# State scan: the turn of v in two parts instead of three, and ScalarE's copies of v and y moved to other steps

**Profiler page.** How to read it: one execution, slowest core, us unless ns; L and a number is a source line. 1 busy time by engine, 2 the same in 40 slices (tenths; PEclk the granted TensorE clock), 3 DMA queues, 4 the chain that set the end, 5 groups by cost and what they waited for, 6 DMA issues and landing times. The chain is left out here.

```text
span 3269.4 us, 81072 instructions
## 1 busy us (share of the span) xinstructions
PE 2328.4 (71%) x35284; PEld 1365.6 (42%) x35284; DVE 2394.7 (73%) x1941; ACT 1624.9 (50%) x2709; POOL 1550.8 (47%) x653
## 2 busy tenths in 40 slices
PE   6764566666666666666676666676798599979588
PEld 3531344444344444344443434344434255545354
DVE  6669678787777777777777867687678777689740
ACT  1545567666666566666566666666323000065220
POOL 0235576666666666566656665656400000069200
PEclk9867688788888888888888888888989799989789
DMA  1266554443535353535344444434500553210351
GB/s 43 92 218 266 144 139 118 114 129 105 137 98 136 92 137 97 132 94 132 98 120 111 113 113 113 118 100 106 176 1 1 143 134 102 58 41 13 73 78 24
DMA packets 149635, 348.19 MB, mean 106 GB/s; under 512 B 47612, under 2 KB 56705, under 8 KB 144289
## 3 DMA queue, kind: packets, MB, share of 16 engines
q1 hardware_dynamic: 148192, 338.88, 38.1%
q10 hardware_dynamic: 1088, 4.13, 0.5%
HBM read 245.73 MB, written 57.29 MB: 93 GB/s over the span
## 5 line engine op out<-in xcount | busy, mean ns | idle before, releaser
L843 POOL TENSOR_TENSOR l0c_hc<-l0c_cb,l0c_h 128x1536 f32<-128x1536 f32 x288 | 995.4, 3456 | 698.2 <-DVE l0c_h L814 689.6
L873 ACT ACTIVATE ps<-l0c_dlt,l0b_na 128x512 f32<-128x512 f32 (+1 forms) x1152 | 626.1, 575 | 692.6 <-DVE l0c_h L814 690.3
L743 PE MATMUL ps<-l0c_img,l0c_vT 64*64 64x64 f32 x27648 | 625.0, 243 | 465.2 <-DVE l0c_r L796 404.2
L796 DVE SCALAR_TENSOR_TENSOR l0c_r<-l0c_r,ps 128x768 f32<-128x768 f32 x576 | 541.0, 939 | 458.2 <-PE ps L743 444.9
L743 PEld LDWEIGHTS ps<-l0c_img,l0c_vT 64*64 64x64 f32 x27648 | 545.6, 153 | 623.0 <-issue 587.5
L814 DVE TENSOR_TENSOR_SCAN l0c_h<-ps,l0c_last,l0c_r 128x768 f32<-128x768 f32 x384 | 695.0, 1810 | 0.6 <-ACT ps L873 0.6
L765 PE MATMUL ps<-l0c_hc,l0c_places 128*64 128x256 f32 (+1 forms) x2304 | 551.8, 609 | 86.8 <-ACT l_Z L866 58.7
L882 ACT ACTIVATE l0c_r<-l0c_S,l0c_floor,l0b_na 128x768 f32<-128x768 f32 x576 | 583.0, 1013 | 0.0
L814 DVE TENSOR_TENSOR_SCAN l0c_h<-ps,l0c_r 128x768 f32<-128x768 f32 x192 | 335.9, 1749 | 0.0
L1547 PE MATMUL ps<-l_prod,l_wa 128*96 128x384 f32 (+1 forms) x888 | 292.2, 493 | 25.8 <-DVE l_prod L1464 25.8
L765 PEld LDWEIGHTS ps<-l0c_hc,l0c_places 128*64 128x64 f32 x2304 | 165.9, 162 | 339.3 <-issue 225.8
(11 more groups left out here) (272 smaller groups left out, 2224.2 us busy)
## 6 DMA issues: line engine op xcount, KB each, us to landing
l0c_cb<-cf SPq DMA_DIRECT2D x768, 192.0 KB, 3.9
l0c_S<-S SPq DMA_DIRECT2D x72, 384.0 KB, 5.4
l0c_dlt<-dlt SPq DMA_DIRECT2D x72, 384.0 KB, 7.7
l_other<-l_p SPq DMA_DIRECT2D x22, 864.0 KB, 5.9
dlt<-l0s_dl SPq DMA_DIRECT2D x36, 384.0 KB, 2.3
v<-l0s_vv SPq DMA_DIRECT2D x36, 384.0 KB, 2.3
S<-l0s_So SPq DMA_DIRECT2D x36, 384.0 KB, 3.0
l0c_v<-v SPq DMA_DIRECT2D x36, 384.0 KB, 4.5
```

The costliest lines, as they stand in the source:

```text
L743: mm = pe.matmul(ps[64 * x:64 * x + 64, o:o + 64], vT[rows, u % 2, c, 64 * s:64 * s + 64], img[rows, q % NI, x, c, :], start=True, stop=True)
L796: dve.scalar_tensor_tensor(rj, rj, 1.0, blocks(j), ALU.add, ALU.mult).then_inc(s_r, 1)
L843: pool.tensor_tensor(hc[:, p % NHP, :, :], rows, h[:, p % NH, :, :], ALU.mult).then_inc(s_hc, 1)
L873: act.activation(da[e % 2][:, part], dlt[:, u % 2, s, part], ACT.Exp, scale=na[:, 0, column(e)]).then_inc(done, 1)
```

**Old kernel.**

| what | before |
|---|---|
| time, median of 3 runs | 3281.41 us (3272.95 to 3283.98) |
| time of the profiled execution, its span | 3271.26 us, 3269.4 us |
| busy share PE, DVE, ACT, POOL | 71%, 73%, 50%, 47% |
| scan stage, rough | from 340 to 2240 us of the span |
| granted TensorE clock from 400 to 2240 us | 0.83 of full speed |
| scan on VectorE (L814), mean of one | 1.81 us with a carried start, 1.75 us without |
| `b_r` on VectorE (L796), mean of one | 0.94 us |
| copy of y on ScalarE (L866), the one at 1000.94 us | 0.79 us |
| copy of a part of v on ScalarE (L889), median of 108 | 0.362 us |

**Task.**

```
h_n[i] = exp(A_n * dlt[i]) * h_n[i-1] + (b factor of n)[i] * v[i] * B_n[i]
y[i]   = sum over n of C_n[i] * h_n[i]
```

**Modification.** v of a unit is turned in two parts, of four chunks of 128 pixels and of two, instead of three parts of two. The turns stand at steps 5 and 9 of TensorE's loop instead of 5, 7 and 9. ScalarE's copies of the parts stand at 9 and 13 of its loop instead of 11, 13 and 15, and its copy of y at 8 instead of 10. The copies are also moved from behind the decays of a pass of the loop to the place between its shared part (of step e) and the own part of step e + 1.

```diff
-        TURN, EMPTY, STORE = (5, 7, 9), (11, 13, 15), LAG + 6
+        TURN, EMPTY, STORE = (5, 9), (LAG + 5, LAG + 9), LAG + 4
...
-                    sp.wait_ge(s_turn, 3 * u)
+                    sp.wait_ge(s_turn, 2 * u)
...
-                pe.wait_ge(s_vt, 3 * u + 3)
+                pe.wait_ge(s_vt, 2 * u + 2)
...
-                    pe.wait_ge(s_vt, 3 * u + part)
-                for c in range(2):
+                    pe.wait_ge(s_vt, 2 * u + part)
+                for c in range(2 if part else 4):
                     for x in range(2):
                         mm = pe.matmul(ps[64 * x:64 * x + 64, PV + 128 * c:PV + 128 * c + 128],
-                                       halves(v[:, :])[:, x, 2 * part + c, :], ident[:, :], start=True, stop=True)
+                                       halves(v[:, :])[:, x, 4 * part + c, :], ident[:, :], start=True, stop=True)
...
-                act.wait_ge(s_turn, 3 * u + part + 1)
+                act.wait_ge(s_turn, 2 * u + part + 1)
                 if u >= 2 and part == 0:
                     act.wait_ge(s_vb, (u - 1) * N)
-                act.activation(vT[:, u % 2, 2 * part:2 * part + 2, :].rearrange("p c x -> p (c x)"), ps[:, PV:PV + 256],
+                lo, hi = (4, 6) if part else (0, 4)
+                act.activation(vT[:, u % 2, lo:hi, :].rearrange("p c x -> p (c x)"), ps[:, PV:PV + 128 * (hi - lo)],
                                ACT.Copy).then_inc(s_vt, 1)
...
                     decay(e, shared_part(e), s_shared)
+                    if n == STORE and 0 < u < U:
+                        store(u - 1)
+                    if n in EMPTY and u + 1 < U:
+                        empty(u + 1, EMPTY.index(n))
                     if e + 1 < J:
...
                         decay(e + 1, own_part(e + 1), s_own)
                     if e and e % 2 == 0:
                         carry(e // 2 - 1)
-                if n in EMPTY and u + 1 < U:
+                elif n in EMPTY and u + 1 < U:
                     empty(u + 1, EMPTY.index(n))
-                if n == STORE and 0 < u < U:
-                    store(u - 1)
```

More of the change, by code:

```diff
@@ L772, in _ @@
             pe.wait_ge(s_places, 16)
-            for part in range(3):
+            for part in range(2):
                 turn(0, part)
```

**Effect.** Change in run time: -9.4%.

The kernel after took 2966.49 us (median of 4 runs, 2958.19 to 2979.02) against 3277.18 us before: a ratio of 0.9057, 95% interval 0.9015 to 0.9099. Of the two profiled executions, 3269.4 us of span became 2961.2 us, 308.2 us less. From the first to the last `b_r` it was 349.6 to 2296.8 us before and 343.1 to 1987.9 us after, 302.4 us less: the gain lies in the scan stage.

What follows compares the result with a forecast made beforehand. A ring of VectorE and TensorE, running at VectorE's 2.58 us a step when undisturbed, was taken as the bound. Waits of 10.4 us less 1.4 added give 9.0 us in 35 units, 315 us: 2970 us, range 2920 to 3050.

Steps and rivals of the forecast that it cites:

- VectorE's idle time ahead of its multiply (`b_r`) in steps 8, 10 and 12: Scan: VectorE's waits for TensorE of 4.74, 3.76 and 1.93 us, 10.4 a unit, 365 us in 35 units, all go.
- step 8 is held twice: Step 8, 4.74 us: TensorE held by the y sum awaiting ScalarE's store, then by part 1's turn awaiting part 0's copy.
- TensorE runs its work in order: Scan: TensorE takes work in order, so a held y sum or turn stops the next product; no separate size.
- step 12 merely pays for the low clock: Step 12: its 1.93 us wait a unit pays for the clock that fell during the earlier waits, and goes.
- the long first turn would cost 1.0 us a unit: First turn, twice as long: adds 0.5 us at full clock, perhaps 3 at the low one; 1.0 taken.
- the copies between the parts of a decay would hold the scan for 0.4 us a unit: ScalarE's copies between a decay's parts: may hold the scan for 0.4 us, an estimate.
- one hand-over less is part of the gain: Turns of v: the change drops one hand-over; the rival said their number decides, ratio 0.945 or more; no chance given.
- added costs: Each of 35 units: long turn and copies between decay parts add 1.4 us, taken off the 10.4 us gain.
- the 60 us forecast as lying elsewhere and staying: Scan: of VectorE's 425 us idle for TensorE, 60 us lie outside steps 8, 10 and 12 and are left.

**Why the prediction was right in its sum, and which steps missed.**

The main cause: ScalarE's copies of y and of the parts of v stood at passes of its loop that come after TensorE has asked for them, and TensorE, held at the y sum (the matmuls that add the states into y) or at a turn of v, could not start the product that VectorE needed. With the copies at the early passes and three parts kept, the kernel took 2961.0 us, a ratio of 0.9038 to before, which is all of the gain: the change as made has 0.9057, with overlapping intervals.

- That VectorE's idle time ahead of its multiply (`b_r`) in steps 8, 10 and 12 of the 16 of a unit would go, forecast as about 365 us in 35 units: the mechanism held, and the size nearly. The three steps had 371.4 us of idle time before and 57.9 us after. That all of it would go was too much.
- That step 8 is held twice, first by the copy of y and then by the copy of a part of v: shown, but the second hold costs next to nothing as long as the first is there. In the kernel before, the turn ahead of step 8 waited 5.0 us in all, against 83.3 us of the y sum. With the copy of y alone moved early the kernel gained only 0.6% (3253.07 us), and the wait moved from the y sum to the turn behind it, 87.6 us in 35 units. With two parts instead of three and all copies late, 3072.19 us, step 10 was cured (135.2 to 13.8 us) but step 8 kept 129.3 of 163.0 us, at the y sum. Each hold hides behind the other; only taking both away pays.
- That TensorE runs its work in order, so that a waiting turn stops a product which could run: shown. With the copy of y alone moved, the multiply that a product waits for had ended at 1007.61 us in one unit, but the product started at 1011.48 us, behind a turn that had stood 3.65 us. The Trainium skill, "PSUM — Partial Sum Buffer", section "Engine vs sequencer instructions", says that matmuls start and complete in program order. The trace agrees.
- That step 12 merely pays for the low clock: half right. With two parts and late copies, step 10 cured and step 8 not, step 12 fell from 73.2 to 21.5 us, so most of it was the aftermath of step 10's wait. In one unit of the kernel before, the granted clock was 0.61 over steps 7 to 11 and 0.93 behind them, a mix of the levels of 1.2 and 2.4 GHz; a y sum took 2.83 us there and 1.51 us behind, and a product 1.56 and 0.93 us. The low stretch begins with TensorE standing 2.65 us for the copy of y. The Trainium skill, "Advanced Engine Details and Errata", section "Clock Domains", states that the array's clock is gated to 1.2 GHz when the array is idle. The trace agrees. So the low clock is a part of the price of steps 8 and 10 as well: of the 371.4 us of the three steps, TensorE's own waits for ScalarE make no more than 190 us (83.3, 5.0 and 102.1). But the remaining 22.4 us of step 12 do not look like a clock matter: in the kernel after they stand in exactly the 27 units of the second to fourth direction, 0.27 to 1.16 us each, and in none of the nine of the first. These 27 add the earlier y to the sum ahead of that product (1.12 us in one unit). No run leaves that out, so this cause is argued.
- That the long first turn would cost 1.0 us a unit: too much. Sixteen matmuls took 1.04 us and not twice 0.61, and steps 6 and 7 together have 53.1 us of idle time against 56.2 before, where 35 us more were forecast. The traces do not fix the price closer: steps 6 and 7 have 53.1, 67.4 and 69.3 us in the three kernels with the long turn and 40.9, 55.4 and 56.2 us in the three without it, 12.4 us more on average, but each group is spread over more than that.
- That the copies between the parts of a decay would hold the scan for 0.4 us a unit: it was 8.8 us in all (9.4 after, 0.6 before), 0.25 us a unit; with the same copies put behind the decays it was 2.6 us and the time did not change beyond its interval.
- That one hand-over less is part of the gain: it is not, once the copies stand early. It would be a second, partial way to the same end.

So two misses partly offset each other. The three steps gave back 313.5 us where 365 were forecast. Where 35 times 1.4 = 49 us of added costs were forecast, steps 6 and 7 fell by 3.1 us, the other steps grew by 9.4 and the scan's wait by 8.8. That makes 298.4 of the 302.4 us by which the stage got shorter. That the forecast of 2970 us came within 4 us of 2966.49 us is therefore in part luck. Of the 60 us forecast as lying elsewhere and staying, the part in steps 6 and 7 indeed stayed.

**What to carry to other kernels.**

When one engine only carries things away for another, look at the pass of its own loop at which it does so, and compare the end of the copy with the first instruction that asks for it: here copies that ended 3.2 and 7.5 us before the request cost nothing, and a copy that ended after it cost the wait and the slow clock behind it. Take away all the holds that stand in a row on the waiting engine before judging any of them; the copy of y moved alone gave 0.6%. With two parts, where late copies no longer held any turn of steps 8 and 10 and only the y sum waited, moving the copies early was worth 3% (a ratio of 0.9377 with two parts and late copies, 0.9057 with early ones). Once no request came before its copy, the number of parts (2961.0 us with three) and the exact slot within a pass (2960.46 us with the copies behind the decays) made no difference beyond the intervals.

**What was not expected of the hardware.**

TensorE pauses in the middle of a product, most often at step 6. The timeline of the kernel after, one such unit:

```profile
948.98 0.34 PE L743 MATMUL ps<-l0c_img,l0c_vT 64*64 64x64 f32 x6
...
951.72 1.45 PE L743 MATMUL ps<-l0c_img,l0c_vT 64*64 64x64 f32 x42 [2.40 <-issue]
...
953.27 0.95 DVE L796 SCALAR_TENSOR_TENSOR l0c_r<-l0c_r,ps 128x768 f32<-128x768 f32 x1 [3.31 <-PE ps L743]
```

Six matmuls of the 48, then 2.40 us in which the profile shows nothing that it waited for, then the rest at the low clock: 42 matmuls in 1.45 us, where 48 take 0.93 us at the higher one. Step 6 has 45.5 us of idle time before and 45.3 us after, and between 37.3 and 59.7 us in the four runs, so nothing that was changed took it away. The second, fifth, sixth, tenth, twentieth and thirtieth unit show 2.1 us or more there in the traces of all six kernels. The place is closer than that: in the second, sixth, tenth, fifteenth and twentieth unit 6, 10, 14, 7 and 4 matmuls are left of the product behind the pause in the three kernels with three parts, and 14, 18, 22, 15 and 12 in the three with two parts. That is eight more each time, and the long turn puts eight more matmuls ahead of that product. So the pause keeps to a count in TensorE's stream of instructions, not to a place in the source and not to a moment. What the cause is was not tried and stays open; with these pauses in it, step 6 is now the largest single item of VectorE's remaining 149 us of idle time ahead of `b_r`.
